# Two-layer recurrent block, one core: order of sums, statistics and normalization between the layers

### Which function is being tuned?

```python
x = L0_attn_x                                  # (4, 1024, 256) f32
xn = _layernorm(x, axis=-1)
s = _L0_attn_ref(xn, ...)                      # windowed attention
g = _silu(_L0_ffn_ref(xn, ...))                # 32 experts, top 1
x = x + s * g                                  # <- mix_silu, mix_mul, mix_sum
xn = _layernorm(x, axis=-1)                    # <- stats, norm of layer 1
s = _L1_attn_ref(xn, ...)                      # products of spectra (FFT of 256)
g = _silu(_L1_ffn_ref(xn, ...))                # 8 experts, top 2
x = x + s * g
return x
```

### Which lines change?

Two quarters of products and sums, and the statistics of the first quarter, now stand ahead of the loop. In the loop, ahead of the normalization of quarter q, stand the statistics of quarter q + 1 and the product and the sum of quarter q + 2 (before: the statistics of q, and product and sum of q + 1). No instruction is added or taken out; ScalarE's root moves with its `stats` item, and the stores of the sums by the SyncE queue with `mix_sum`.

```diff
@@ -385,16 +385,20 @@
         for q in range(QUARTERS):
             add("mix_load", q)
             add("mix_silu", q)
-        add("mix_mul", 0)
-        add("mix_sum", 0)
+        for q in range(2):
+            add("mix_mul", q)
+            add("mix_sum", q)
+            if q == 0:
+                add("stats", 1, 0)
         for q in range(QUARTERS):
             g = 4 * q
-            add("stats", 1, g)
             if q and q % 2 == 0:
                 need(("route1_turn_out", g - 8))
             if q + 1 < QUARTERS:
-                add("mix_mul", q + 1)
-                add("mix_sum", q + 1)
+                add("stats", 1, g + 4)
+            if q + 2 < QUARTERS:
+                add("mix_mul", q + 2)
+                add("mix_sum", q + 2)
             add("norm", 1, g)
             if q:
                 need(("spectrum_out", *SPECTRA_AHEAD[q - 1]))
```

### What does the profiler show before the change?

One profiled execution on the slowest core, in us unless ns is written; L12 is line 12 of the kernel. 1 busy time (PEld: TensorE's weight loads), 2 busy tenths in 40 slices (PEclk: granted clock), 3 DMA queues, 4 the chain that ended last, 5 costly groups with the idle time before them and its releaser, 6 DMA issues.

```text
span 1147.2 us, 16791 instructions
## 1 busy us (share of the span) xinstructions
PE 1033.6 (90%) x6152; PEld 886.9 (77%) x6152; DVE 692.5 (60%) x1494; ACT 528.7 (46%) x1095; POOL 405.5 (35%) x385
## 2 busy tenths in 40 slices
PE   3558899999999984788899999999999999999993
PEld 3347788888888863577788898988888888888882
DVE  7578777777777857688754644474766200137862
ACT  4424654555545536642344545445453233345641
POOL 1036544554455450000333322322231345432344
PEclk9779999999999997996999999999999999999997
DMA  9914335555565337525477655545234679889961
GB/s 302 275 51 147 92 102 175 161 163 176 159 199 187 121 100 246 171 85 234 117 276 289 245 192 188 193 178 199 106 129 185 217 266 341 322 317 335 394 269 65
DMA packets 120401, 228.65 MB, mean 199 GB/s; under 512 B 14938, under 2 KB 103914, under 8 KB 115328
## 3 DMA queue, kind: packets, MB, share of 16 engines
q1 hardware_dynamic: 106448, 189.31, 47.9%
q0 software_dynamic: 13872, 38.27, 10.2%
HBM read 166.98 MB, written 62.79 MB: 200 GB/s over the span
## 4 chain that ended last, share of the span: by engine, by line
PE 74%; DVE 12%; ACT 6%; DMA 3%; issue 2%; POOL 1%; SPq 1%; ACTq 0%; POOLq 0%; DVEq 0%
PE PS L1302 20%; PE PS L1312 20%; PE PS L1201 6%; PE PS L1086 4%; PE PS L1036 4%; PE PS L1140 3%; PE PS L1095 2%; PE PS L1167 2%; PE PS L1211 2%; PE PS L1178 2%; PE PS L1153 2%; PE PS L1277 1%; PE PS L1288 1%; DVE KB L1478 1%; ACT XN L2182 1%
## 5 line engine op out<-in xcount | busy, mean ns | idle before, releaser
L1302 PE MATMUL PS<-xgT,WE 128*128 128x256 f32 (+1 forms) x1248 | 256.2, 363 | 4.3 <-ACT hT L2251 3.6
L2251 ACT ACTIVATE hT<-PS,WE 128x256 f32<-128x256 f32 (+1 forms) x312 | 140.2, 454 | 237.0 <-PE PS L1302 233.9
L1302 PEld LDWEIGHTS PS<-xgT,WE 128*128 128x128 f32 x1248 | 220.3, 191 | 33.1 <-ACT hT L2251 5.7
L1312 PE MATMUL PS<-WE,hT 128*128 128x256 f32 x1104 | 244.6, 379 | 0.0
L1312 PEld LDWEIGHTS PS<-WE,hT 128*128 128x128 f32 x1104 | 207.4, 190 | 27.0
L1905 DVE TENSOR_TENSOR y<-PS,WE 128x512 f32<-128x512 f32 (+1 forms) x38 | 24.3, 639 | 221.4 <-PE PS L1312 221.4
L2351 POOL DMA_INDIRECT xg<-xn_dram,token_of x71 | 74.6, 1051 | 144.4 <-DVE result_of L1821 119.5
L2363 POOL DMA_INDIRECT result<-y,result_of x53 | 53.7, 1013 | 179.1 <-DVE y L1905 172.1
L1036 PE MATMUL PS<-XT,Wf 128*128 128x256 f32 x384 | 95.7, 406 | 3.3 <-ACT Z L2029 3.3
L1036 PEld LDWEIGHTS PS<-XT,Wf 128*128 128x128 f32 x384 | 76.6, 205 | 15.8 <-ACT Z L2029 4.9
L2310 POOL TENSOR_TENSOR prob<-prob,row_sum 128x512 f32<-128x512 f32 x56 | 58.6, 1047 | 60.6 <-DVE row_sum L1516 60.3
(11 more groups left out here) (276 smaller groups left out, 1719.0 us busy)
## 6 DMA issues: line engine op xcount, KB each, us to landing
WE<-in_experts SPq DMA_DIRECT2D x39, 2180.0 KB, 9.4
wgu<-in_w_gate SPq DMA_DIRECT2D x32, 256.0 KB, 2.8
wgu<-in_w_up SPq DMA_DIRECT2D x32, 256.0 KB, 3.1
wdn<-in_w_down SPq DMA_DIRECT2D x32, 256.0 KB, 3.8
result<-zeros SPq DMA_DIRECT2D x16, 512.0 KB, 4.9
xs<-late_dram SPq DMA_DIRECT2D x16, 512.0 KB, 12.7
both<-result SPq DMA_DIRECT2D x16, 512.0 KB, 9.6
table<-zeros POOLq DMA_DIRECT2D x1, 5160.0 KB, 33.1
```

What stands on the lines that cost most here:

```text
L1302: m = e.matmul(PS[:, FIRST_H_BANK + nth % HR, 0:rows], W1[n % WR][:, k, c * P:(c + 1) * P], xgT[:, n % 2, k, 0:rows], start=k == 0, stop=k ...
L1312: m = e.matmul(PS[:, u.bank, j * D:(j + 1) * D], hT[:, n % 2, c, j * P:(j + 1) * P], W2[n % WR][:, c, :], start=c == 0, stop=c == KF - 1)
L2251: e.activation(hT[:, n % 2, c, 0:rows], PS[:, FIRST_H_BANK + (KF * n + c) % HR, 0:rows], ACT.Gelu_apprx_tanh, bias=b1[n % WR][:, c:c + 1], ...
```

### How long did it take before?

| | us |
|---|---|
| median of 3 runs | 1152.22 (1151.48 to 1152.24) |
| profiled execution | 1149.36, its span 1147.2 |
| granted clock of TensorE, mean | 0.959 |
| PE / DVE / ACT / POOL busy | 1033.6 / 692.5 / 528.7 / 405.5 |
| stretch between the layers | about 430 to 489 |
| granted clock in 466 to 473, 473 to 477, 477 to 489 | 1.00, 0.57, 1.00 |

### Did it help?

The edit hardly moved the run time (-0.29%).

| | before | after |
|---|---|---|
| median of 22 runs, us | 1152.23 (1147.17 to 1154.62) | 1149.82 (1144.52 to 1152.56) |
| ratio | | 0.9971, 95% interval 0.9961 to 0.9982 |
| span of the profiled execution | 1147.2 | 1145.8 |
| TensorE's mean granted clock | 0.959 | 0.959 |

The ratio is 3.3 us of 1152 (2.1 to 4.5 us); the medians differ by 2.4 us. Single runs of either kernel spread over 7 to 8 us, so the stage between the layers is read from the traces, two of each kernel, where it repeats to 0.05 us.

A forecast was written before the change was run, and what follows sets the result against it. The prediction took VectorE's pace of 5.34 us per quarter to bound the stage up to reciprocal 5, then ScalarE and TensorE. Savings of 1.0 + 0.45 + 0.65 = 2.1 us led to 1149.9 us, range 1147.4 to 1152.0.

The forecast's parts named there:

- 2.1 us saved in the stage: Between the layers: the routing starts 2.1 us earlier, summed as 1.0 + 0.45 + 0.65 us.
- VectorE's idle time is filled and reciprocal 0 barely slips: Before reciprocal 0: about 4.7 us of moved work fills VectorE's 4.62 us idle; reciprocal 0 slips about 0.1 us.
- Reciprocal 5 comes 1.0 us earlier: VectorE, quarters 0 to 5: at 5.34 us per quarter without waits, reciprocal 5 stands at 470.1 instead of 471.09.
- Round trips before normalizations 6 and 7, 0.45 and 0.65 us: ScalarE, late quarters: 0.43 us between root and normalization 6 goes; before normalization 7 root and trip go, about 0.2 + 0.45.
- the low-clock quarter, set to 0 in the likeliest case: TensorE, quarter 5: spectrum matmuls take 3.24 us against 1.89, a price of 1.35; no change counted in the 2.1.
- the reverse of its risk: TensorE, quarter 5: if it runs at full clock after the change, over 1 us more is gained.
- VectorE's further lead is worth nothing from quarter 5 on: From reciprocal 5 on, ScalarE and TensorE set the pace, so VectorE's further lead saves 0 us.
- The risk that the stretch moves to where it hurts: TensorE between the layers: low-clock stretches fall elsewhere once matmuls sit closer together, costing 1.35 us per quarter.
- The forecast's bad case: TensorE: two more quarters at low clock take 2.7 us, more than the 2.1 gained; kernel 1152.8 us.
- The gain passes through to the end: From the routing of layer 1 on: the 2.1 us reach the kernel's end, as that chain is serial.

### Why the time came out as predicted, and what the stage did instead

The main cause is that ScalarE makes the root of a quarter one quarter before it is used. Before, a quarter went back and forth: the root on ScalarE, reciprocal and shift on VectorE, then the normalization on ScalarE; that is the round trip. Reciprocal, root and normalization q are those of quarter q, and the stage is the time from reciprocal 0 to the first instruction of the routing: 45.96 us before and 41.94 after. With the roots put back directly ahead of their normalization, and all else as changed, the kernel took 1.0003 times the time of before (0.9989 to 1.0017) and the stage 45.92 us, as before. A stretch of low clock on TensorE, which makes one quarter slow, decides how much early roots save. With quarter 5 slow under both orders they save 2.4 us of the stage (45.96 to 43.58). In the traces of the changed kernel quarter 3 was slow, which costs nothing with early roots and 1.64 us with the roots put back; that is the rest of the 4.0 us. With the roots ahead but the sums behind the normalization, which leaves 3.11 us of VectorE's first idle time open, it took 0.9972 (0.9960 to 0.9984), against 0.9971 for the full change.

- **The forecast time, 1149.9 us**: measured 1149.82. The sum gives 1152.22 - 2.1 = 1150.1; for the 0.2 us below that no term is named. The step behind it, 2.1 us saved in the stage, was too small: the traces show 4.02 us (45.96 to 41.94, in second traces 45.91 to 41.95). The ratio over 22 runs says 3.3 us for the whole kernel, with 2.1 to 4.5 inside its interval. So both the 2.1 and the 4.0 us agree with the timing; only the traces tell them apart, and the closeness of the median is partly luck.
- **VectorE's idle time is filled and reciprocal 0 barely slips**: right. Its wait went from 4.62 us to none, and it stands 12.10 us behind VectorE's first product, before 11.96. (In the second trace of the changed kernel it still waited 0.42 us for root 0.) That this idle time was the largest wait did not make it the cause: filled without early roots, it brought nothing (45.92 us).
- **Reciprocal 5 comes 1.0 us earlier**: 27.81 us behind reciprocal 0 before and 26.67 after, 1.14 us. Normalization 5 gained 1.15 us (28.22 to 27.07).
- **Round trips before normalizations 6 and 7, 0.45 and 0.65 us**: right in mechanism and a little small. From normalization 6 to 7 it took 3.81 us and takes 3.14: 0.67. Before normalization 6 it is 0.54: it starts 0.09 us after root 7 starts, where it stood 0.63 us behind the start of root 6. From normalization 7 to the routing it is 6.37 us both times. Sum of these: 1.15 + 0.54 + 0.67 = 2.36 us.
- **The mis-sized term: the low-clock quarter, set to 0 in the likeliest case.** The 1.66 us that are left of 4.02 are here. From the start of normalization 5 to the start of the next root it took 6.93 us before, with quarter 5 at the low clock, and 5.27 after, at 1.00. The price of a slow quarter on the path was put at 1.35 us, from its eight spectrum matmuls alone (3.24 - 1.89); the transposes ahead of them were slow too, so that the spectrum matmuls began 2.33 us behind normalization 5 (473.83 - 471.50), and 2.03 after (472.72 - 470.69). The prediction had named this as the reverse of its risk, at over 1 us. It took the stretch to stay in quarter 5; in both traces of the changed kernel it lay in quarter 3. Normalization 5 before, then after:

```profile
471.50 1.58 ACT L2182 ACTIVATE XN<-X,shift,rstd 128x256 f32<-128x256 f32 x3 [1.98 <-DVE shift L1355]
```

```profile
470.69 1.59 ACT L2186 ACTIVATE XN<-X,shift,rstd 128x256 f32<-128x256 f32 x3 [0.31 <-DVE shift L1359]
```

- **VectorE's further lead is worth nothing from quarter 5 on**: right there, as the chain of work that ended last stays on ScalarE and TensorE from normalization 5 (470.69) to the routing after the change. But the lead, of the roots with it, is what lets a slow quarter 3 pass, and the sum had no term for that. After it, normalization 4 started 1.7 us after its shift was ready (467.02, shift done at 465.32), normalization 5 again waited 0.31 us for VectorE, and reciprocals 4 and 5 kept the pace of 5.34 us. With the roots late, the same slow quarter 3 made VectorE wait 2.12 instead of 0.48 us and the 1.64 us were lost. With the matmuls of quarter 1 doubled, the old order waited 1.73 us more, and the new one had caught up at normalization 3. In quarter 5 the lead did not help: with the stretch there (and the doubled quarter 1, which was hidden) the changed order took 43.58 us, 1.64 more than with it in quarter 3.
- **The risk that the stretch moves to where it hurts**: it moved, in the favourable direction. Doubling one quarter's matmuls moved it again, from quarter 5 to 2 in the old order and from 3 to 5 in the new one, so its place depends on the work around it (one trace of each doubled kernel). Even the bad place, quarter 5, left 2.4 us of gain in the stage. The forecast's bad case, two more quarters at the low clock on the path and 1152.8 us, lay outside its own range and did not occur.
- **The gain passes through to the end**: on the whole, but not in each execution. The first pair of traces keeps only 1.4 us of 3.7 (the start of the routing, 489.24 to 485.56; that is 0.34 us less than the stage's 4.02, as reciprocal 0 of the changed kernel stood that much later), the second 4.2 of 4.8 us. In the first, the gather of the rows of the first expert block, a transfer on the chain of work that ended last, took 8.37 us against 7.35, and the block's first matmuls ran longer, 10.18 us against 8.86, at a granted clock of 0.50 in 551 to 555 and 0.65 in 555 to 559. First line the kernel before, second the changed one:

```profile
554.53 8.86 PE L1302 MATMUL PS<-xgT,WE 128*128 128x256 f32 x32 [0.69 <-ACT xgT L2238]
```

```profile
551.65 10.18 PE L1306 MATMUL PS<-xgT,WE 128*128 128x256 f32 x32 [0.69 <-ACT xgT L2242]
```

In the second trace of the changed kernel the same matmuls took 8.65 us; so 10.18 is not a lasting price. The gather was longer there too (8.15 against 7.50). It took 7.18 us, though, in the trace with the roots ahead and the sums behind the normalization, so early roots alone do not lengthen it. Why it was longer was not tested; as an estimate from these traces it gives back 0.6 to 1.0 us of the stage's 4.0, which would fit the 3.3 us of the ratio.

The Trainium skill, in "Trainium Architecture — The Big Picture", section "Inside one NeuronCore", says that each engine has its own instruction stream and meets the others only at semaphores. By that, an instruction can run only when those ahead of it in its own stream have had their turn; the traces agree, as moving the eight roots of 0.20 us within ScalarE's stream alone took away the gain. The Trainium skill's "TensorE: Matmul & The Clock Gate", section "What's actually happening", says that the gate either passes all pulses or half of them. The traces agree: inside every slow stretch of this stage windows of 1 us read a granted clock of 0.50 (474 to 476 before, 463 to 465 after), between the stretches 1.00, and values between stand only at the edges. Eight spectrum matmuls took 1.89 us at 1.00, and 3.0 to 3.5 us where a stretch covered most of them.

### What carries over to other kernels?

When two engines pass a small result back and forth once per block, look at the order in each engine's own stream: making the small result one block ahead removes the round trip and lets the pair absorb one slow block. A long wait in front of such a loop is a poor guide to what can be gained; ask whether filling it lets the next dependent step start, for here filling 4.6 us alone gave nothing. And when a few matmuls on the path run at a reduced clock, ask which block they would fall into after the change: that was worth 1.6 us here, beside 2.4 us for the order itself. No run here shows how to foresee it.

### What did the runs show of the hardware?

Quarter 0's matmuls ran in part at the low clock in all eight traces. Beyond them, one quarter in the middle of this stage did in seven traces, with the granted clock at 0.50 in windows of 1 us and its eight spectrum matmuls at 3.2 to 3.5 us instead of 1.89, and two quarters in the eighth (quarters 3 and 4, with the roots late: 3.31 and 3.02 us). The place was the same in two executions of the same kernel (quarter 5 before, quarter 3 after), and with eight extra matmuls in quarter 1 it was another (quarter 2 in the old order, 5 in the new one). What sets it was not isolated.
